# A decoder block on eight cores: late weights and spread rows loaded behind the last stack read, and a new order of steps

## What was changed

`late_sb` and `rows_sb` are no longer loaded with the fixed rows at the start, but in a step of their own, `lw`, the last of the SP queue. The two biases that stood under the same semaphore get one of their own (`s_bias2`) and stay early. The copy of the cross query weights becomes a step of its own, `hq`, later on GpSimd. The table is replanned for all engines: order and banks differ, the steps are else the same.

```diff
--- before.py
+++ after.py
@@ -108,49 +108,50 @@
 
 
 ORDER_TABLE = """
-fx, dc, xt 0 0, hra, hr, kwrite 0, kwrite 1, kwrite 2, qwrite 0, qwrite 1, qwrite 2, wqs, xc 0 0, xt 1 7, kproj 0 2,
-kz1 0, kproj 1 1, qproj 0 3, krest 0 0 2, krest 1 0 1, xc 1 7, qproj 1 0, kza 2, vproj 0 3, kpart 0 0 2, ls 0, ls 1,
-kpart 1 0 1, krest 0 1 2, krest 1 1 1, lx 0, lx 1, q0c 3, kpart 0 1 2, qrest 0 0, mx0 0 4 5 6 7, qrest 1 0,
-mx0 1 0 1 2 3, vproj 1 5, p1 0, nt0 0 7, sc0 0 4 5 6 7, mx0 2 0 1 2 3, kpart 1 1 1, nt0 1 5, kread 0, kz 0 0,
-qpart 0 0, sc0 1 4 5 6 7, mx0 3 0 1 2 3, kpart 0 2 2, kz 1 0, pv0 0 6, kpart 1 2 1, pv0 1 6, max 4 0 7, max 4 1 5,
-vc 0 3, max 4 2 3, mr0 0 4 5 6 7, max 4 3 2, nt0 2 1, ctx 6, qpart 1 0, p1 1, np0 0, mr0 1 0 1 2 3, max 5 0 7, np0 1,
...
+hra, dc, wqs, xt 0 2, xt 1 0, p1 0, xc 0 2, xc 1 0, kproj 0 1, p1 1, kpart 0 0 1, qproj 0 6, kza 1, fx, ls 0,
+kproj 1 3, ls 1, lx 0, lx 1, kpart 1 0 3, kz 0 4, kz 1 4, qproj 1 0, kz1 4, qpart 0 0, krest 0 0 1, q0c 6,
+mr0 0 4 5 6 7, kpart 0 1 1, kpart 1 1 3, hr, krest 1 0 3, np0 0, kpart 0 2 1, kwrite 0, qrest 0 0, mr0 1 0 1 2 3,
+vproj 0 2, krest 0 1 1, krest 1 1 3, mx0 0 4 5 6 7, qpart 1 0, qrest 1 0, np0 1, kwrite 1, mx0 1 0 1 2 3,
+mr0 2 0 1 2 3, hw, vproj 1 6, nt0 0 7, sc0 0 4 5 6 7, np0 2, mx0 2 0 1 2 3, nt0 1 5, mr0 3 0 1 2 3, sc0 1 4 5 6 7,
+mx0 3 0 1 2 3, kpart 1 2 3, pv0 0 5, pv0 1 5, pf, max 4 0 6, nt0 2 7, vc 0 2, max 4 1 4, max 4 2 2, mr_ 4 0 6,
+qpart 2 0, vc 1 6, nc0 0 7, max 4 3 3, sc0 2 5 6 0 1, max 5 0 7, ex0 0 0 4 5, mr_ 4 1 4, kwrite 2, ot 0 4, np0 3,
...
+eo 2 7, re 5 6, ra 7 5, p3 1, eo 3 7, p3 2, eh 6 4, ge 5 0, eo 4 6, eh 7 5, re 6 0, eo 5 6, eo 6 0, re 7 3, lw,
+ge 6 4, ge 7 5, eo 7 3
@@ -302,6 +303,7 @@
         s_wv = sem("s_wv")
         s_ctxw = sem("s_ctxw")
         s_late = sem("s_late")
+        s_bias2 = sem("s_bias2")
         s_own = sem("s_own")
         s_before = sem("s_before")
         s_kfixed = sem("s_kfixed")
@@ -467,13 +469,14 @@
                 for at, row, n in ((SLOPES, 0, PARTS), (0, PARTS, TOP)):
                     sp.dma_start(Qs[at:at + n], q_fixed[row:row + n]).then_inc(s_qfixed, 16)
                 sp.dma_start(Ks[SLOPES:SLOPES + PARTS], k_fixed[0:PARTS]).then_inc(s_kfixed, 16)
-
                 sp.dma_start(bias2_sb[:], late[:, 6 * C + 2:6 * C + 4].rearrange("(d h) o -> h d o", d=HD))\
-                    .then_inc(s_late, 16)
-                sp.dma_start(rows_sb[:], rows.partition_broadcast(P)).then_inc(s_late, 16)
-                sp.dma_start(late_sb[:], late).then_inc(s_late, 16)
+                    .then_inc(s_bias2, 16)
                 sp.dma_start(own_sb[:], own).then_inc(s_own, 16)
                 sp.dma_start(ctxw_sb[:], ctxw).then_inc(s_ctxw, 16)
+
+            def later_weights():
+                sp.dma_start(late_sb[:], late).then_inc(s_late, 16)
+                sp.dma_start(rows_sb[:], rows.partition_broadcast(P)).then_inc(s_late, 16)
 
             def head_rows():
 
@@ -517,7 +520,7 @@
                 sp.wait_ge(s_pickpad, 1)
                 sp.dma_start(picks_sb[0:PARTS * E], picks).then_inc(s_rankpicks, 16)
 
-            play({"pi": load_picks, "pk": rank_picks, "fx": fixed_rows_in, "hr": head_rows, "kwrite": write_k, "qwrite": write_q, "kread": read_k, "qread": read_q})
+            play({"pi": load_picks, "pk": rank_picks, "fx": fixed_rows_in, "lw": later_weights, "hr": head_rows, "kwrite": write_k, "qwrite": write_q, "kread": read_k, "qread": read_q})
             sp.wait_ge(s_result, E)
             sp.dma_start(out, result[(E - 1) % 2][:]).then_inc(s_out, 16)
             sp.wait_ge(s_out, 16)
@@ -573,8 +576,10 @@
                 pool.wait_ge(s_ctxw, 16)
                 pool.tensor_copy(wk2_heads[:].rearrange("p (h d) -> p h d", d=HD),
                                  wk2_sb.rearrange("p (d h) -> p h d", d=HD)).then_inc(s_wk2, 1)
-                if new(s_late, 48):
-                    pool.wait_ge(s_late, 48)
+
+            def cross_query_weights():
+                if new(s_late, 32):
+                    pool.wait_ge(s_late, 32)
                 pool.tensor_copy(wq2_heads[:].rearrange("p (h d) -> p h d", d=HD),
                                  wq2_sb.rearrange("p (d h) -> p h d", d=HD)).then_inc(s_wq2, 1)
 
@@ -651,7 +656,7 @@
                 stacks_read()
                 pool.dma_start(tile[:, at:at + n], src[:, at:at + n]).then_inc(s_moew, 16)
 
-            play({"pf": later_fills, "pb": load_before, "p1": first_deviation, "p2": second_deviation, "p3": third_deviation, "hw": head_weights, "ca0": first_causal, "k2m": context_heads, "owni": own_tokens, "ca": causal, "bf": before_in_slots, "mw": weights})
+            play({"pf": later_fills, "pb": load_before, "p1": first_deviation, "p2": second_deviation, "p3": third_deviation, "hw": head_weights, "hq": cross_query_weights, "ca0": first_causal, "k2m": context_heads, "owni": own_tokens, "ca": causal, "bf": before_in_slots, "mw": weights})
 
         @block.scalar
         def _(act):
@@ -736,8 +741,8 @@
                 if new(s_vpad, 4):
                     act.wait_ge(s_vpad, 4)
                 act.copy(v2_heads[:, :, 0:HD], ps[k][0:M, 0:C].rearrange("p (h d) -> p h d", d=HD)).then_inc(s_v2, 1)
-                if new(s_late, 48):
-                    act.wait_ge(s_late, 48)
+                if new(s_bias2, 16):
+                    act.wait_ge(s_bias2, 16)
                 act.activation(k2full[:], ps[k][:, W:W + MP], ACT.Identity, bias=bias2_sb[:, 1:2]).then_inc(s_k2full, 1)
 
             def copy_negmax(n, k):
@@ -975,7 +980,7 @@
                 t = Q_BLOCKS[q][-1]
                 dve.wait_ge(s_res, q + 1)
                 if q == 0:
-                    dve.wait_ge(s_late, 48)
+                    dve.wait_ge(s_late, 32)
                     if new(s_shares, 1):
                         dve.wait_ge(s_shares, 1)
                     for own_at in range(NT):
@@ -1405,8 +1410,8 @@
 
             def residual(m, k):
                 tiles = Q_BLOCKS[m]
-                if new(s_late, 48):
-                    pe.wait_ge(s_late, 48)
+                if new(s_late, 32):
+                    pe.wait_ge(s_late, 32)
                 if new(s_onT, m + 1):
                     pe.wait_ge(s_onT, m + 1)
                 bank = take(k, s_res, m + 1)
```

More of the change, by code:

```diff
@@ L151 @@
-eh 5 5, rb 0 7, ra 3 1, ka 7 1, kb 5 3, kb 6 3, eo 0 0, th, ra 4 4, kb 7 3, ptc 1 4, p2 2, rb 1 3, eo 1 0, wt,
-re 0 0, ra 5 2, re 1 0, re 2 0, eo 2 0, mw 7, ge 3 3, p3 0, re 3 0, ge 4 2, at 1, p3 1, ge 5 5, ra 6 4, p3 2, re 4 5,
-ge 6 7, ge 7 6, re 5 5, re 6 3, eo 3 0, ra 7 1, eo 4 5, eh 6 7, eo 5 5, eh 7 6, eo 6 3, eo 7 2, re 7 2
+hra, dc, wqs, xt 0 2, xt 1 0, p1 0, xc 0 2, xc 1 0, kproj 0 1, p1 1, kpart 0 0 1, qproj 0 6, kza 1, fx, ls 0,
+kproj 1 3, ls 1, lx 0, lx 1, kpart 1 0 3, kz 0 4, kz 1 4, qproj 1 0, kz1 4, qpart 0 0, krest 0 0 1, q0c 6,
@@ new lines @@
+mr_ 4 2 2, max 5 1 7, mr_ 4 3 3, ex0 0 1 6 7, max 5 2 6, nmt 4 3, ctx 2, mr_ 5 0 7, max 5 3 5, nt0 3 1, nc0 1 5,
+max 6 0 4, max 6 1 0, max 6 2 7, ex0 1 0 4 5, sc0 3 5 6 1 2, ex0 1 1 6 7, nmp 4, max 6 3 3, max 7 0 0, on 0 4,
+oc 0 5, max 7 1 7, nc0 2 7, max 7 2 4, max 7 3 5, max 8 0 6, max 8 1 0, ca0 0 0, ex0 2 0 5 6, pv0 2 2, nmt 5 7,
+ex0 2 1 0 1, owni, pv0 3 2, k2c 2, max 8 2 7, qwrite 0, nc0 3 1, nmc 4 3, mr_ 5 1 7, sc 4 0 4, ex0 3 0 5 6, ot 1 2,
+sc 4 1 3, max 8 3 6, ex0 3 1 1 2, nmc 5 7, mr_ 5 2 6, oc 1 2, ex 4 0 4, mr_ 5 3 5, mr_ 6 0 4, mr_ 6 1 0, sc 4 2 7,
@@ new lines @@
+nmp 5, mr_ 6 2 7, ca0 0 1, ca0 1 0, max 9 0 5, ont 0 2, sc 5 0 1, ca0 1 1, mr_ 6 3 3, ex 4 1 3, ca0 2 0, ex 4 2 7,
+mr_ 7 0 0, sc 5 1 0, max 9 1 4, mr_ 7 1 7, mr_ 7 2 4, mr_ 7 3 5, onc 0 2, ex 5 0 1, mr_ 8 0 6, mr_ 8 1 0, nmt 6 3,
+ex 5 1 0, max 9 2 7, mr_ 8 2 7, on 1 2, ca0 2 1, nmc 6 3, nmp 6, max 9 3 6, ex 5 2 2, sc 5 2 2, res 0 5, ex 6 0 0,
+sc 6 0 0, max 10 0 1, sc 6 1 4, sc 6 2 7, nmc 7 5, nmt 7 5, ex 6 1 4, pv 4 0 2, pv 4 1 2, mr_ 8 3 6, pb, ex 6 2 7,
+sc 7 0 3, ca0 3 0, pv 5 0 2, ex 7 0 3, nmc 8 0, pv 5 1 2, oc 2 2, ex 7 1 1, nmt 8 0, max 10 1 4, mr_ 9 0 5,
@@ new lines @@
+mr_ 9 1 4, ex 7 2 5, ca0 3 1, nmp 7, ex 8 0 7, sc 7 1 1, max 10 2 3, qwrite 1, sc 7 2 5, x2t 0 6, mr_ 9 2 7, ot 2 0,
+sum 0 5, hq, ex 8 1 5, nmp 8, sc 8 0 7, ca 4, mr_ 9 3 6, max 10 3 4, sc 8 1 5, nmc 9 7, ex 8 2 2, ex 8 3 5, oc 3 3,
+mr_ 10 0 1, ex 9 0 1, pv 6 0 3, ex 9 1 4, nmt 9 7, q2c 0 7, sc 8 2 2, ex 9 2 3, sc 8 3 5, pv 6 1 3, pv 7 0 3, k2m,
+nmc 10 2, pv 7 1 3, sc 9 0 1, mw 0, sc 9 1 4, ca 5, qwrite 2, ex 9 3 6, q2 0 7, p2 0, ex 10 0 7, ca 6, sx 0,
+max 11 0 5, onc 1 6, ex 10 1 1, max 11 1 1, mr_ 10 1 4, sc 9 2 3, pv 8 0 0, mr_ 10 2 3, on 2 0, nmt 10 2, nmc 11 6,
@@ new lines @@
+nmp 9, ex 10 2 7, ex 10 3 5, ot 3 3, sc 9 3 6, x2d 0 6, oc 4 0, max 11 2 5, sc 10 0 7, mr_ 10 3 4, ex 11 0 7,
+ex 11 1 4, max 11 3 4, sc 10 1 1, ex 11 2 0, q2c 1 5, ont 1 6, xs 0, nmp 10, mr_ 11 0 5, sc 10 2 7, res 1 6,
+ex 11 3 7, mr_ 11 1 1, sc 10 3 5, oc 5 2, on 3 3, mw 1, mr_ 11 2 5, cnc 0 0, mr_ 11 3 4, cnc 1 7, cmx 0 1 2 3 4,
```

(17 more changed lines are left out.)

## What the kernel has to compute

```python
def reference(x, ctx_768, ...):
    # attention: 16 heads of 8, ALiBi slopes, causal
    qkv = x @ W_qkv.T
    scores = einsum('bhqd,bhkd->bhqk', q, k) * scale - slopes * rel
    scores = where(causal_mask, finfo.min, scores)
    out = einsum('bhqk,bhkd->bhqd', softmax(scores), v) @ W_o.T
    # cross-attention over 77 context tokens, then an MLP
    q = x @ Wq + bq; k = y @ Wk + bk; v = y @ Wv + bv
    h = relu(attention(q, k, v) @ W1 + b1); out = h @ W2 + b2
    # experts: each takes the 128 tokens with the highest gate probability
    probs = softmax(x @ gate_w)
    top_p, top_idx = top_k(probs_et, cap)
    y = (gelu(xin @ w1) @ w2) * top_p
    # x = x + attn(ln(x)); x = x + xattn(ln(x), ctx); x = x + ffn(ln(x))
```

## Where the time went without the edit

| | us |
|---|---|
| time, median of 2 | 106.08 (105.56 to 106.6) |
| profiled execution, its time | 106.31 |
| its span on the slowest core (core 5) | 104.6 |
| spans of the eight cores | 103.3 to 104.6 |

### One profiled run, no edit

How to read it: one execution, slowest core, us unless ns; L and a number is a source line. 1 busy time by engine, 2 the same in 40 slices (tenths; PEclk the granted TensorE clock), 3 DMA queues, 4 the chain that set the end, 5 groups by cost and what they waited for, 6 DMA issues and landing times.

```text
span 104.6 us, 3318 instructions; the slowest of 8 cores (103.3 to 104.6 us)
## 1 busy us (share of the span) xinstructions
PE 93.8 (90%) x1337; PEld 72.2 (69%) x1337; DVE 75.1 (72%) x251; ACT 59.4 (57%) x133; POOL 35.1 (34%) x73
## 2 busy tenths in 40 slices
PE   5959988795899999998999989989999999999990
PEld 3727667564566767676776766757787689899990
DVE  4963195855999999999993845396248765896871
ACT  0799615532648797998859159527853325932220
POOL 6569010470099098398822604000002220000000
DMA  1422960577509994400000294600000000000000
GB/s 55 124 71 49 291 168 21 160 186 212 158 6 238 291 331 103 141 8 6 0 0 0 53 182 179 199 8 0 0 9 0 0 0 6 0 0 0 0 0 25
DMA packets 4426, 8.58 MB, mean 82 GB/s; under 512 B 838, under 2 KB 2838, under 8 KB 4254
## 3 DMA queue, kind: packets, MB, share of 16 engines
q0 software_dynamic: 1232, 4.46, 14.8%
q1 hardware_dynamic: 2842, 3.71, 13.3%
q10 hardware_dynamic: 338, 0.22, 0.7%
HBM read 7.60 MB, written 0.66 MB: 79 GB/s over the span
## 4 chain that ended last, share of the span: by engine, by line
PE 50%; DVE 32%; issue 6%; ACT 5%; ACTq 2%; POOL 1%; POOLq 1%
DVE nmax L929 14%; PE bank L1585 7%; PE bank L1576 4%; PE bank L1387 4%; PE bank L1245 3%; PE bank L1164 3%; PE bank L1472 3%; PE bank L1447 3%; PE bank L1490 2%; PE bank L1363 2%; PE bank L1253 2%; ACT headrow L682 2%; DVE xn L877 2%; PE bank L1513 2%; ACTq L443 1%
## 5 line engine op out<-in xcount | busy, mean ns | idle before, releaser
L929 DVE TENSOR_REDUCE nmax<-bank 128x1 f32<-128x384 f32 (+1 forms) x32 | 17.9, 614 | 1.1 <-PE bank L1345 1.1
L757 ACT ACTIVATE prob<-bank 128x512 f32<-128x512 f32 x28 | 15.4, 595 | 1.8 <-PE bank L1363 1.7
L635 POOL TENSOR_TENSOR rstd<-veps,neghalf 128x2 f32<-128x2 f32 (+1 forms) x8 | 5.2, 648 | 25.9 <-DVE veps L873 25.9
L913 DVE TENSOR_REDUCE nmax<-bank 128x4 f32<-128x1024 f32 (+1 forms) x8 | 7.3, 953 | 6.0 <-PE bank L1253 6.0
L1344 PE MATMUL bank<-Ks,Qs 83*128 83x384 bf16 (+1 forms) x32 | 10.1, 355 | 1.1 <-issue 1.1
L798 ACT ACTIVATE prob<-bank 77x512 f32<-77x512 f32 x16 | 8.6, 594 | 2.6 <-PE bank L1476 2.6
L1363 PE MATMUL bank<-Qs,Ks 83*128 83x128 bf16 x112 | 9.4, 219 | 0.2 <-DVE on L954 0.2
L622 POOL TENSOR_SCALAR_AFFINE_SELECT prob<-prob 128x512 f32<-128x512 f32 x8 | 5.1, 634 | 11.5 <-ACT prob L723 11.1
L1363 PEld LDWEIGHTS bank<-Qs,Ks 83*128 83x128 bf16 x112 | 7.0, 98 | 2.4 <-issue 0.8
L723 ACT ACTIVATE prob<-bank 128x768 f32<-128x768 f32 x8 | 6.0, 808 | 4.5 <-PE bank L1284 4.5
L847 ACT ACTIVATE hidden<-bank 128x512 f32<-128x512 f32 x8 | 4.7, 603 | 6.9 <-PE bank L1576 4.6
(11 more groups left out here) (180 smaller groups left out, 215.1 us busy)
## 6 DMA issues: line engine op xcount, KB each, us to landing
mw_sb<-in_mw POOLq DMA_DIRECT2D x8, 512.0 KB, 5.8
Ks<-k_scr SPq DMA_DIRECT2D x2, 576.0 KB
Qs<-q_scr SPq DMA_DIRECT2D x6, 96.0 KB
late_sb<-in_late SPq DMA_DIRECT2D x1, 390.0 KB, 7.2
k_scr<-kparts SPq DMA_DIRECT2D x3, 128.0 KB, 4.5
x_sb<-in_x SPq DMA_DIRECT2D x2, 128.0 KB, 2.9
before_sb<-in_before POOLq DMA_DIRECT2D x1, 256.0 KB, 7.3
q_scr<-qparts SPq DMA_DIRECT2D x3, 64.0 KB, 3.2
```

What stands on the lines that cost most here:

```text
L757: act.activation(prob[n % PRB][:, i * S:(i + 1) * S], ps[k][:], ACT.Exp).then_inc(s_exp, 1)
L913: ins = dve.tensor_reduce(nmax0[n % 2][:, lt], four[:, :, cols], AX.X, ALU.max, negate=True)
L929: dve.tensor_reduce(nmax[n - NG][:, i:i + 1], ps[k][:, 0:key_blocks(n) * P], AX.X, ALU.max, negate=True)\
```

## Timing with the edit

Run time went up by 1.1%.

| | before | after |
|---|---|---|
| median time, us | 106.25 (105.56 to 106.83, 10 runs) | 107.92 (107.15 to 111.52, 11 runs) |
| ratio after to before | | 1.0107, 95% interval 1.0068 to 1.0146 |
| spans of the eight cores, us | 103.3 to 104.6 | 104.8 to 105.5 |

The kernel became slower by 1.1%: 106.25 x 0.0107 = 1.14 us (0.72 to 1.55). That lies inside the 2% band, but clear of noise. 106.25 + 1.14 = 107.4 us is above the forecast's range of 104.0 to 106.8 us. In some executions, and in all of the kernel with the new order alone, the cores of one die have a lower granted clock: ratios leave such executions out, the medians above hold some of them, and the new order alone is read from the cores of the other die.

What follows compares the result with a forecast made beforehand. The prediction took the slowest core to wait for memory up to the first stacked-key product, with VectorE nearly full from 25 to 50 us. Sum: 106.1 - 0.9 + 0.1 = 105.3 us, range 104.0 to 106.8 us.

Steps and rivals of the forecast that it cites:

- The load move removes up to 1.26 us: Up to the first stacked-key product: moving the late load removes at most 1.26 us on the late core, 0.9 us counted.
- Moving the weights costs nothing: Late weights sent around 22 us land near 30 us, before TensorE's first product with them at 38.42 us; no cost.
- The new order runs the same instructions in full streams: From 25 to 50 us VectorE is nearly full, so reordering wins a few tenths at most; put at 0, half a microsecond either way.
- A small cost at the start: At the start, ScalarE makes the first query part before the query copy that the first maxima need; about 0.4 us.
- The way to a slower time: New order makes VectorE wait in full stretches while the slowest core stays late: over 2% loss at 108.4 us, chance 0.05.
- within 2%: Whole kernel: the outcome that the time changes by no more than 2% either way, given chance 0.82.

## Looking back

### Why the prediction was wrong

**The main cause.** The new order lets GpSimd work just when VectorE starts steps that it holds up. All of the loss lies in one stretch, from VectorE's first residual (`x_sb`, at 38.6 us) to its second maxima over 1232 columns of the cross-attention. VectorE is idle there for 2.6 of 18.1 us before and 2.1 of 19.6 us after. Its instructions, each matched to itself, became 1.50 us longer there, and the stretch became 1.50 us longer (18.09 to 19.59 us on core 0). With GpSimd's causal selects of tiles 2 and 3 (128x512, 0.65 us each) left out of the new kernel the stretch fell to 18.37 us and the time to 0.9992 of before. With every step kept, and only the issues of the expert weights and of one mask moved on GpSimd, so that they no longer stand ahead of those selects, three VectorE steps fell from 0.52, 0.58 and 0.73 us to 0.17, 0.16 and 0.34 us and the stretch to 18.41 us. The spans fell with it, from 104.8 to 105.5 us down to 103.8 to 104.2; the ratio to before of that kernel, 1.0037 (0.9957 to 1.0118), is too wide to add to this.

The Trainium skill, page "SBUF — State Buffer", section "Who interferes with whom", states the rule: VectorE and GpSimd share one pair of SBUF ports. An instruction of VectorE with two SBUF inputs contends for it with a GpSimd instruction that reads SBUF, and so does one with a single source in a two-port mode; whichever is issued first holds the pair for its whole length. The trace agrees with the hold-up: on core 0 the held-up steps of this stretch (a subtraction of two SBUF tensors, a cast and two scalings from SBUF to SBUF) end 0.02 to 0.08 us after the select beside them. Which of the two was issued first it doesn't show. By the same section a `tensor_reduce` on this chip never contends, and the maxima of 512 columns, which read PSUM, take 0.68 us beside a select and without one.

**Step by step.**

- *The load move removes up to 1.26 us on the core whose stack is late, next to nothing elsewhere; I counted 0.9 us.* The mechanism was right, the size too large. With the load moved alone the read-back started at 14.1 to 14.6 us on all cores instead of 14.5 to 16.3 us, but the time fell by 0.38 us only (0.9964, interval 0.9927 to 1.0001). I sized the term by the late core of one profiled execution. Over the executions behind the ratio the slowest core was now one, now another, at 103.9 to 105.4 us before and 103.8 to 104.3 us with the load moved. On one core of the profiled execution held-up steps took 0.53 us back (a stretch of 18.63 instead of 18.10 us).
- *Moving the weights costs nothing, they land near 30 us.* Right: sent at 21.16 us, 8.3 us to landing, first copied by GpSimd at 33.23 us and first used by TensorE at 38.28 us.
- *The new order runs the same instructions in full streams, so it can win or lose half a microsecond at most.* This is the step that failed: the order cost 1.49 us (a stretch of 19.59 instead of 18.10 us with the new order alone). The instructions are the same, 251 on VectorE, but their durations aren't a property of the instruction alone: VectorE's busy time rose from 75.1 to 77.3 us. I took the fullness of the stretch (24.24 of 25.00 us) as a bound on what a new order can do. It bounds only the gain; in a full stretch each held-up step counts in full.
- *A small cost at the start, ScalarE's first query part ahead of the copy of the queries.* Not there: on core 0 the first maxima start at 12.59 us, before at 12.69 us.
- *The way to a slower time: VectorE waits in the full stretches.* The stretch was right, the form wrong. VectorE's wait for the second cross maxima got shorter (1.62 to 1.10 us), as two steps moved into it; the loss sat inside its busy time.

The sum as measured: -0.38 us for the load and +1.49 us for the order give +1.1 us, and the whole change cost 1.14 us. The agreement is closer than the load's term allows, as its interval reaches from -0.78 to 0.01 us. The chance of 0.82 for "within 2%" came true because the loss was small, not because the order was neutral.

**Not every held-up step costs.** On core 0 after, two subtractions before 38 us took 0.64 and 0.53 us, 0.45 and 0.37 us more than before, and yet the first residual came at the same time (38.59 against 38.57 us). The first stands ahead of a wait for TensorE, 1.29 us before and 0.84 us after on core 2, and went into it. Against the second stand two other steps there that were 0.12 and 0.11 us shorter than before; what made up for the rest wasn't isolated.

### What to carry to other kernels

When steps are reordered, look beside each instruction that reads two SBUF tensors, or casts or scales SBUF to SBUF, on a full VectorE. If a GpSimd operation of 0.6 us starts just ahead of it, add what is left of that operation, less the step's own time (by an estimate from these traces: with 0.49 us of a select left, a step of 0.17 us took 0.35 us more). Compare the busy time of an engine before and after for the same count of instructions. On core 0 VectorE's 251 took 77.1 instead of 75.1 us, and 1.50 of these 2.0 us lay where they cost time, while the views of waits showed less waiting. An issue of a weight transfer on GpSimd also delays what stands behind it there: here such issues put three selects into steps of VectorE.

### What the runs showed of the hardware

- A VectorE step of two columns was held up nearly as long as one of 128: 0.35 us (0.17 to 0.52) and 0.40 us (0.34 to 0.73). What counted was how much of the select was left, 0.49 and 0.65 us; both steps ended within 0.08 us of its end.
- The issue of a DMA on GpSimd held up some steps of VectorE and not others. Two scalings of 128 columns at 41.77 us, beside issues from 41.72 us on, took 0.59 us together, as before without an issue beside them. But in the kernel before, on core 0, a cast of four columns that started 0.26 us into an issue (the second of the two below, from 29.50 us) took 0.28 instead of 0.16 us and ended with it, at 30.03 us, while the subtraction behind it, beside the next issue, took its usual 0.17 us:

```profile
28.73 1.30 POOL L652 DMA_DIRECT2D mw_sb<-in_mw  x2
29.76 0.28 DVE L936 CAST nmp<-nmax 128x4 bf16<-128x4 f32 x1
30.02 0.54 POOL L569 DMA_DIRECT2D before_sb<-in_before  x1
30.07 0.17 DVE L937 TENSOR_TENSOR nmp<-nmax,nmp 128x4 bf16<-128x4 f32 x1
```

- At 54.50 us on core 0 the record of VectorE's scaling starts 0.02 us ahead of that of the select, on all cores alike, and it was VectorE that was held up (0.73 us). The order of starts in the records is no safe sign of who is held up when both begin within a few hundredths.
- Leaving work out of GpSimd can slow the kernel: without the selects the kernel before took 1.0069 of its time (1.0029 to 1.0109), because GpSimd's steps behind them (`before_at`, `before_share`) moved into steps of VectorE and made its stretch 0.41 us longer.
